# Chunk 0 of an eight-core RWKV block: the projection bias split moves to VectorE, and GpSimd's casts of weights are sent in another order

## The edit

The bias b_proj, times 1/scale, is needed as the sum of three bf16 rows in bpj. It was read as one row of 1024 and split on GpSimd, in memory of h. It now comes with the constants as 128 x 8 and is split on VectorE into bh, right after the second scale is known, and three DMAs spread each part over a row of bpj. GpSimd sends the casts of k and v in each round first; the padding of bpj follows the second round, the casts to memory run two rounds behind, and the eight casts of W_o and the last two rounds of casts to memory come after the loop. TensorE waits for bpj's rows ahead of the first projection's end; ScalarE's wait for them ahead of h goes.

```diff
+        bt = sb("bt", [128, 8])
+        bh = sb("bh", [128, 24], BF16)
...
                         if i == 0:
+                            e.wait_ge(q_B, 16 * 4)
                             e.wait_ge(q_hml, 16 * 3)
...
                     if m == 1:
+                        e.wait_ge(v_sc, 2)
+                        e.tensor_scalar(bt[:, :], vec[:, 72:80], scl[:, 4:5], None, ALU.mult
+                                        ).then_inc(v_bs, 1)
+                        for n in range(3):
+                            part = bh[:, 8 * n:8 * n + 8]
+                            e.wait_ge(v_bs, 2 * n + 1)
+                            e.tensor_copy(part, bt[:, :]).then_inc(v_bs, 1)
+                            if n < 2:
+                                e.wait_ge(v_bs, 2 * n + 2)
+                                e.tensor_tensor(bt[:, :], bt[:, :], part, ALU.subtract
+                                                ).then_inc(v_bs, 1)
                         e.wait_ge(q_fs, 16 * 8)
...
-                            if i == 0 and fb == 0:
-
-                                e.wait_ge(q_hml, 16 * 3)
...
                 e.wait_ge(v_qd, ALL_STAGED)
-                e.memset(bpj[:, :], 0.0).then_inc(g_pad, 1)
-                e.wait_ge(g_pad, 2)
-                for j in range(4):
-                    e.dma_start(out=bpj[32 * j:32 * j + R, :], in_=w_bpjB[:, :]
-                                ).then_inc(q_B, 16)
-
-                e.wait_ge(q_bias, 16)
-                e.tensor_scalar(bt, bp, scl[0:1, 4:5], None, ALU.mult).then_inc(g_bias, 1)
-                for n in range(3):
-                    e.wait_ge(g_bias, 2 * n + 1)
-                    e.tensor_copy(bh[n], bt).then_inc(g_bias, 1)
-                    if n < 2:
-                        e.wait_ge(g_bias, 2 * n + 2)
-                        e.tensor_tensor(bt, bt, bh[n], ALU.subtract).then_inc(g_bias, 1)
-                e.wait_ge(g_bias, 6)
-                e.wait_ge(q_B, 16 * 4)
-                for n in range(3):
-                    e.dma_start(out=bpj[32 * n + R:32 * n + R + 1, :], in_=bh[n]
-                                ).then_inc(q_hml, 16)
                 for db in range(8):
                     cast_slab(slab_k(0, db), w_wk, db)
                     cast_slab(slab_v(0, db), w_wv, db)
+                    if db == 1:
+                        e.memset(bpj[:, :], 0.0).then_inc(g_pad, 1)
+                        e.wait_ge(g_pad, 2)
+                        for j in range(4):
+                            e.dma_start(out=bpj[32 * j:32 * j + R, :], in_=w_bpjB[:, :]
+                                        ).then_inc(q_B, 16)
+                        e.wait_ge(v_bs, 6)
+                        for n in range(3):
+                            e.dma_start(out=bpj[32 * n + R:32 * n + R + 1, :].rearrange(
+                                "one (p j) -> one p j", j=8),
+                                in_=bh[:, 8 * n:8 * n + 8]).then_inc(q_hml, 16)
+                    if db >= 2:
+                        cast_rows(wr_s, w_wr, db - 2, q_cr)
+                        cast_rows(wk_s, w_wk, db - 2, q_ck)
+                        cast_rows(wv_s, w_wv, db - 2, q_cv)
+                for db in range(8):
                     e.dma_start(out=wo[:, db * 1024:(db + 1) * 1024],
                                 in_=w_wo[db * 128:(db + 1) * 128, :]).then_inc(q_wo, 16)
+                for db in range(6, 8):
                     cast_rows(wr_s, w_wr, db, q_cr)
                     cast_rows(wk_s, w_wk, db, q_ck)
                     cast_rows(wv_s, w_wv, db, q_cv)
...
-                e.dma_start(out=bp, in_=w_bpj[:, :]).then_inc(q_bias, 16)
```

More of the change, by code:

```diff
@@ L88, in build_nc @@
     y = nc.dram_tensor("y", [ROWS, C], F32, kind="ExternalOutput").ap()
-    w_vec = din("w_vec", [128, 72])
+    w_vec = din("w_vec", [128, 80])
     w_wk = din("w_wk", [C, C]); w_wv = din("w_wv", [C, C]); w_wr = din("w_wr", [C, C])
@@ L94, in build_nc @@
     w_bfcB = din("w_bfcB", [4 * R, C]); w_bpjB = din("w_bpjB", [R, C])
-    w_bpj = din("w_bpj", [1, C])
     eye_f = din("eye_f", [128, 128]); eye_b = din("eye_b", [128, 128], BF16)
@@ L120, in build_nc @@
         s_ones3 = sb("s_ones3", [128, 1])
-        vec = sb("vec", [128, 72])
+        vec = sb("vec", [128, 80])
         ew = sb("ew", [128, 8])
@@ L153, in build_nc @@
         e1, ab, ee = terms_f[:, 0:512], terms_f[:, 512:1536], terms_f[:, 1536:2048]
-        split_f = h[:, :].bitcast(F32)
-        bp, bt = split_f[0:1, 0:1024], split_f[0:1, 1024:2048]
-        bh = [h[0:1, 4096 + n * 1024:5120 + n * 1024] for n in range(3)]
         PA = ctx.enter_context(nc.psum_tensor("PA", [128, 2048], F32))
@@ L184, in build_nc @@
         v_t1 = sem("v_t1"); v_rw = sem("v_rw"); v_sg = sem("v_sg"); v_y = sem("v_y")
-        g_pad = sem("g_pad"); g_bp = sem("g_bp"); g_bias = sem("g_bias")
-        q_small = sem("q_small"); q_a = sem("q_a"); q_bias = sem("q_bias")
+        g_pad = sem("g_pad"); v_bs = sem("v_bs")
+        q_small = sem("q_small"); q_a = sem("q_a")
         q_B = sem("q_B"); q_hml = sem("q_hml"); q_wo = sem("q_wo")
@@ L958 @@
             [cols(L0_attn_time_decay), cols(L0_attn_time_first), cols(L0_attn_time_mix_k),
-             cols(L0_attn_time_mix_v), cols(L0_attn_time_mix_r), cols(L0_ffn_b_fc)], axis=1)),
+             cols(L0_attn_time_mix_v), cols(L0_attn_time_mix_r), cols(L0_ffn_b_fc),
+             f32(L0_ffn_b_proj).reshape(128, 8)], axis=1)),
         "w_wk": slabs(f32(L0_attn_Wk)), "w_wv": slabs(f32(L0_attn_Wv)),
@@ L969 @@
         "w_bpjB": np.ascontiguousarray(f32(L0_ffn_B_proj).T),
-        "w_bpj": np.ascontiguousarray(f32(L0_ffn_b_proj).reshape(1, C)),
         "eye_f": np.eye(128, dtype=np.float32),
```

## The computation

```python
xn = layernorm(x)
xx = shift_by_one_row(xn)
k = (xn * mix_k + xx * (1 - mix_k)) @ Wk.T          # v and r likewise
s = (sigmoid(r) * wkv_scan(decay, first, k, v)) @ Wo.T
h = gelu(xn @ q8(W_fc).T + b_fc + 2 * (xn @ A_fc.T) @ B_fc.T)
f = h @ q8(W_proj).T + b_proj + 2 * (h @ A_proj.T) @ B_proj.T
out = x + s * silu(f)                               # q8: fake quantisation, scale = max|w| / 127
```

## Where the time went without the edit

| | before |
|---|---|
| time, median of 3 runs | 3076.72 us (3073.61 to 3076.91) |
| the profiled execution: its time | 3079.46 us |
| the profiled execution: span of the slowest core (core 6) | 3077.9 us (cores: 3064.4 to 3077.9) |
| PE busy | 2818.0 us, 92% of the span |
| DVE / ACT / POOL busy | 1967.1 / 1399.9 / 53.9 us |
| DMA moved | 405.40 MB, of it 15.48 MB by GpSimd's queue |

### Profiler output for the unedited kernel

How to read it: one execution, slowest core, us unless ns; L and a number is a source line. 1 busy time by engine, 2 the same in 40 slices (tenths; PEclk the granted TensorE clock), 3 DMA queues, 4 the chain that set the end, 5 groups by cost and what they waited for, 6 DMA issues and landing times.

```text
span 3077.9 us, 42600 instructions; the slowest of 8 cores (3064.4 to 3077.9 us)
## 1 busy us (share of the span) xinstructions
PE 2818.0 (92%) x13606; PEld 1244.8 (40%) x13606; DVE 1967.1 (64%) x2791; ACT 1399.9 (45%) x1830; POOL 53.9 (2%) x81
## 2 busy tenths in 40 slices
PE   0017899999999999999999999999999999999999
PEld 0003344444444444444444444444444444444444
DVE  5567648667584856758484866758485775748382
ACT  0444417264462716355371726446271635537171
POOL 0013100000000000000000000000000000000000
PEclk9999999999999999999999999999999999999999
DMA  8848835353444625353453535344452535344341
GB/s 256 257 127 154 174 98 152 96 162 93 141 132 116 166 81 161 93 154 100 134 147 101 152 92 161 92 142 129 117 164 84 161 93 155 96 138 130 103 124 45
DMA packets 267933, 405.40 MB, mean 132 GB/s; under 512 B 97858, under 2 KB 97987, under 8 KB 267332
## 3 DMA queue, kind: packets, MB, share of 16 engines
q1 hardware_dynamic: 261700, 387.20, 44.0%
q0 software_dynamic: 6016, 15.48, 3.7%
HBM read 360.33 MB, written 48.23 MB: 133 GB/s over the span
## 4 chain that ended last, share of the span: by engine, by line
PE 67%; DVE 13%; issue 6%; DMA 5%; SPq 4%; ACT 3%; POOL 1%; DVEq 1%; ACTq 0%; POOLq 0%
PE PA L316 27%; PE PA L297 16%; PE PV L352 7%; PE PA L256 7%; PE PK L256 4%; PE PV L256 3%; DVE ext L509 2%; DMA ring<-wfc_s 2%; DVE ext L536 2%; SPq L861 1%; SPq L855 1%; SPq L881 1%; DVE den L531 1%; DMA stg<-w_wfc 1%; DVE xr L533 1%
## 5 line engine op out<-in xcount | busy, mean ns | idle before, releaser
L297 PE MATMUL PA<-xn_ct,ring 128*128 128x512 bf16 x4096 | 914.1, 381 | 30.9 <-DMA ring<-wfc_s 29.9
L316 PE MATMUL PA<-wpj,h 128*128 128x512 bf16 x4096 | 905.1, 379 | 8.5 <-ACT h L741 8.5
L297 PEld LDWEIGHTS PA<-xn_ct,ring 128*128 128x128 bf16 x4096 | 400.9, 98 | 524.7 <-issue 50.5
L316 PEld LDWEIGHTS PA<-wpj,h 128*128 128x128 bf16 x4096 | 398.4, 98 | 498.1 <-issue 21.8
L699 ACT ACTIVATE gt<-PA,scl 128x512 f32<-128x512 f32 x128 | 86.3, 687 | 785.4 <-PE PA L325 751.5
L741 ACT ACTIVATE h<-PA,vec,scl 128x512 bf16<-128x512 f32 x512 | 356.7, 777 | 1.6
L509 DVE TENSOR_TENSOR_SCAN ext<-vw,ext,PK 128x512 f32<-128x512 f32 x128 | 164.0, 1281 | 299.9 <-PE PK L256 279.5
L741 ACT ACT_TABLE_LOAD x128 | 164.2, 1283 | 283.9 <-PE PA L303 283.1
L564 DVE TENSOR_TENSOR gt<-gt,PV 128x512 f32<-128x512 f32 x128 | 87.8, 686 | 274.4 <-PE PV L352 211.8
L256 PE MATMUL PA<-xr,ring 128*128 128x512 bf16 x1024 | 226.5, 382 | 23.4 <-DVE xr L468 23.4
L256 PE MATMUL PK<-xk,ring 128*128 128x512 bf16 x1024 | 243.3, 380 | 0.6 <-DMA ring<-w_wk 0.6
(11 more groups left out here) (97 smaller groups left out, 2343.3 us busy)
## 6 DMA issues: line engine op xcount, KB each, us to landing
ring<-wfc_s SPq DMA_DIRECT2D x512, 256.0 KB, 2.8
xld<-xd SPq DMA_DIRECT2D x64, 512.0 KB, 5.7
xres<-xd SPq DMA_DIRECT2D x128, 256.0 KB, 3.2
y<-xres SPq DMA_DIRECT2D x128, 256.0 KB, 3.3
ring<-wr_s SPq DMA_DIRECT2D x120, 256.0 KB, 7.4
ring<-wk_s SPq DMA_DIRECT2D x120, 256.0 KB, 2.7
ring<-wv_s SPq DMA_DIRECT2D x120, 256.0 KB, 2.7
stg<-w_wfc SPq DMA_DIRECT2D x8, 2048.0 KB, 27.7
```

Of the source, the lines that this page charges most:

```text
L297: t = e.matmul(p, w[:, cb * 128:(cb + 1) * 128], xn_ct[:, o:o + 512], start=(cb == 0), stop=False)
L316: e.matmul(p, h[:, fb * 512 + tb * 128:fb * 512 + (tb + 1) * 128], wpj[:, o:o + 512], start=(fb == 0), stop=False)
```

## Expected

It took the DMA engines as chunk 0's bound, the last cast's landing setting its end: landing 4 to 5 us earlier, less 1 to 2 us for the slower clock, net gain 3 us, so 3073.5 us, between 3066 and 3080 us.

## On the chip

About level: a run takes 0.21% more time than it did.

The changed kernel takes 3084.12 us (median of 9 runs, 3079.8 to 3087.9), against 3076.91 us before. The ratio is 1.0021, 95% interval 1.0012 to 1.0030: slower by 0.2%, some 6.5 us (3.7 to 9.2 us by the interval).

The account below looks back on a forecast made before the run.

Parts of the forecast that it names:

- what sets the end: End of chunk 0: the last cast to memory, landing at 372 us, sets it; PE waits at 430.6 us behind it.
- the start of the casts: GpSimd in chunk 0: the first k cast starts some 6 us earlier, not 18, needing the fifth r product's ring slot.
- TensorE sooner, and to no use: Chunk 0: PE gets through the k and v blocks some 20 us sooner, then waits longer before the same output product.
- The slower clock: PE after its longer wait in chunk 0: returning at a slower clock gives back 1 to 2 us.
- the idle time of the DMA engines: Chunk 0 up to the last cast's landing: less behind it, so it lands 4 to 5 us earlier, near 367 us.
- 3.8 us of work moved to the front: Start of chunk 0's casts: two casts move ahead of 242 us, leaving 3.8 us less behind it.
- 4 us of new idle time in the first blocks: Blocks 0 and 1 of chunk 0: without casts to memory they leave the engines an estimated 4 us idle.
- 4.7 us of old gaps: DMA engines in chunk 0 before: idle gaps of 4.7 us should mostly close, with fourteen casts queued at the end.
- The way to the other side: Blocks 2 to 7: held-back casts leave engines idle, last lands at 380 us, time 3085 us; chance of slower 0.11.

## Review

### Why the prediction was wrong

Times of landings and starts in this part count from a core's first r product, where the products of chunk 0 begin, and are means of the eight cores where no core is named. The rows, and times said to be the profile's, count from the start of the profiled span.

**The cause.** The kernel became slower because the new order of the casts left the DMA engines idle for 5.0 us more ahead of the last cast to memory (16.8 us against 11.8 us, in the mean of eight cores, at an equal 133.1 us of work). SyncE sends the transposes of chunk 1 only after that cast has landed, so all that follows in chunk 0 moved by as much: chunk 1 began 5.5 us later, and the time rose by some 6.5 us (3.7 to 9.2 us by its interval). With the new order put alone into the old kernel the whole loss was there (ratio 1.0021, interval 1.0011 to 1.0032); with the bias split on VectorE and the old order it was gone (1.0000, 0.9989 to 1.0010).

**Right for the changed kernel, half right for the old one: what sets the end.** The prediction took the landing of the last cast as what sets the end of chunk 0. With the transposes of chunk 1 sent ahead of SyncE's wait for the casts, chunk 1 of the changed kernel began 14.5 us sooner, and the ratio to the kernel before was 0.9978 (0.9968 to 0.9988). In the old kernel the same edit brought no time that shows (0.9996, 0.9984 to 1.0008). The prediction had read its profile as TensorE waiting there for the step behind the landing, but TensorE's longest wait in the projection was 0.1 us: the old kernel had two limits that ended at one place. The change moved one of them, TensorE's work, 13.8 us forward, and the other, the casts, 5.0 us back, and the later one counts.

**Right: the start of the casts.** It said that k's first cast would start some 6 us sooner, not by all of the time that GpSimd had spent on the bias, since the slab's ring slot is free only after the fifth r product. The cast went out 11.7 us after the first r product in the slowest core, against 16.6 us: 4.9 us. The split on VectorE costs nothing that shows; from the first to the last of its six operations it takes 1.6 us, while ScalarE is at its first tile (VectorE's timeline):

```profile
178.10 0.23 DVE L607 TENSOR_SCALAR bt<-vec,scl 128x8 f32<-128x8 f32 x1
...
179.53 0.17 DVE L612 CAST bh<-bt 128x8 bf16<-128x8 f32 x1
```

**Partly right: TensorE sooner, and to no use.** It said that TensorE would be through the k and v blocks some 20 us sooner and would only wait longer. It was 13.8 us sooner (128.7 us against 142.4 us after its first r product) and then waited 17.0 us. The slower clock that it returned at was foreseen to cost 1 to 2 us. In the slowest core it cost (3.57 - 1.89) + (7.61 - 7.07) = 2.2 us, by TensorE's timeline:

```profile
407.99 7.07 PE L314 MATMUL PA<-wpj,h 128*128 128x512 bf16 x32
414.90 0.38 PE L324 MATMUL PA<-bpj,mid 128*128 128x512 bf16 x1
433.33 3.57 PE L351 MATMUL PV<-wo,sr 128*128 128x512 bf16 x8 [18.05 <-DVE gt L563]
436.70 7.61 PE L314 MATMUL PA<-wpj,h 128*128 128x512 bf16 x32
444.14 0.38 PE L324 MATMUL PA<-bpj,mid 128*128 128x512 bf16 x1
444.36 1.89 PE L351 MATMUL PV<-wo,sr 128*128 128x512 bf16 x8
```

The eight output products after the wait take nearly twice what they take otherwise: the engine was idle for 18 us and came back at the lower of its two levels (1.2 and 2.4 GHz), a granted clock of 0.50 in these 3.57 us:

```profile
433.33:436.90 3.57, 3.57 (x9) 1.28 (x10) 3.44 (x6) 0.69 (x1) 0.00 (x0) 0.50 0.46 125
```

The Trainium skill's page "TensorE: Matmul & The Clock Gate", section "Part 1: The HAM clock gate", says that a gate sets the array's clock by how busy the engine has been; these rows agree.

**Wrong: the idle time of the DMA engines.** This is the step that failed. The prediction counted 3.8 us of work moved to the front, 4 us of new idle time in the first blocks, and 4.7 us of old gaps that "should mostly close" since fourteen casts queue at the end, and so had the landing 4 to 5 us sooner; it came 5.0 us later. Measured: the front gained 1.9 us, not 3.8; the new early gap was 4.9 us, near the 4 foreseen; the old gaps gave 1.5 + 0.8 us, not 4.7; and a second new gap of 4.1 us opened in the middle, 65 to 95 us after the first r product, which the sum did not have and which is the largest of these misses. -1.9 + 4.9 + 4.1 - 1.5 - 0.8 gives 4.8 us of the 5.0 us. The old gaps did close, but there was less in them: the 4.7 us were read off two stretches of the slowest core. In the mean of the eight cores the late gap held 1.4 us. The early one was, in that slowest core, the time just before GpSimd's first k and v casts reached the engines (a busy share of 0.02 from 243 to 244 us of the profile's time), which the front had counted already.

The reasoning behind it took casts that come late in the program as a reserve that fills any gap. They are none: GpSimd sends its DMAs in program order, so a k cast that waits for a ring slot holds back everything behind it. In the slowest core it held them for 22.7 us. Up to that wait, which ran from 279.6 to 302.4 us of the profile's time, GpSimd had sent 19 casts behind those of r. The engines' busy share was still 0.98 from 280 to 298 us, and 0.44 from 298 to 306 us. Before, GpSimd had waited in the same way (18.2 us ahead of a k cast in its slowest core), but the old order had sent 30 casts up to there, W_o's among them, and the share was 1.04. The Trainium skill's page "DMA: Bandwidth & Descriptors", section "Anatomy of one DMA", says that the DMA engines don't wait on semaphores, and that the wait happens on the issuing sequencer before dispatch. That agrees with GpSimd's rows here. With W_o sent in the first two rounds, the early gap went (busy share 1.03 at 20 to 35 us) and chunk 1 began 4.4 us sooner than in the changed kernel; the time of that kernel, at a ratio of 1.0007 (0.9986 to 1.0028), can't be told from the one before or from the changed one.

**The way to the other side.** The prediction's strongest way to a slower kernel was this one, the engines idle because the casts are held back, at 3085 us. The time came out as it said (3084.12 us), but in part by luck: the landing it assumed (380 us) was later than the 373.7 us of the slowest core (both by the profile's time), and of the new idle time only the 4.1 us lie in blocks 2 to 7, where it put it; the 4.9 us lie in blocks 0 and 1. It should have had the greater weight: the profile before already showed GpSimd waiting for ring slots.

**What stays open.** What made GpSimd's wait in the middle so long is read from the trace only: TensorE, which has to free the slot, waits 14.1 us for an expansion slab that SyncE sent late, behind fetches of x that wait for VectorE. No run took that wait away. It isn't enough by itself, since SyncE paused there for as long in the kernel before (9.4 us, against 9.2 us).

### What to carry to other kernels

Where a DMA queue is the limit of a stage, count its idle time up to the last landing, not the order in which pieces become useful: a transfer that needs nothing belongs ahead of one that waits for a buffer, because the queue's issuer waits in program order. Speeding up the consumers of the first pieces buys nothing while something later waits for the last piece; look for that wait first. Here, taking the transposes out from behind it turned the same change from 0.2% slower than before into 0.2% faster.

### What was not expected of the hardware

The work of the DMA engines hardly depends on the order of the casts, and so on what runs side by side: from the first r product to the last landing it was 133.1 us of all sixteen engines, in the mean of eight cores, both before and after. With the old order put back it was 132.5 us, with the new order alone in the old kernel 131.9 us, and with W_o sent in the first two rounds 134.9 us. Only the transposes sent early took SyncE longer beside the casts: 48.1 us for the 32, in the slowest core of the run with them first, against 41.5 us in that of the changed kernel (means of the eight cores: 49.3 us against 41.1 us).
